# A mixture-of-experts transformer layer: dense selection inside the first product, token weights carried with the rows, results loaded five batches ahead

### Which function is being tuned?

```python
x = x + attention(layernorm(x), W_K, W_Q, W_V, W_O)   # causal
n = layernorm(x)
gates = softmax(n @ gate_w, axis=-1)
topk_g, topk_i = jax.lax.top_k(gates, 2)
tok_w = topk_g.sum(axis=-1)
sel = (topk_i[:, :, None] == jnp.arange(8)[None, None, :]).any(axis=1)
h = gelu(einsum('nd,edh->enh', n, w1) + b1[:, None, :], approximate=False)
y = einsum('enh,ehd->end', h, w2) + b2[:, None, :]
x = x + einsum('end,ne,n->nd', y, sel, tok_w)
```

### What does the change do?

- The mask product is gone. Instead, the selection is added to the first layer's sum in PSUM as one more product: 0 for a chosen expert, -2^60 for another, so that Gelu gives 0.
- The `up` products rotate over four banks instead of two, and the second dense batch accumulates in two other banks than the first.
- Each sorted row carries two words, the token's weight and its row; the block's output is multiplied by the weight where it was copied. Combining a batch then is two plain additions, on two tiles of tokens at once.
- The rows of `token_y` are laid out so that one partition's 8 rows of a batch lie behind each other; one load of 1 MB takes the place of two of 512 KB. There are five buffers instead of two.
- The rows of padding are written earlier, and the scatters wait for the weights.

```diff
...
@@ -117,11 +118,11 @@
     NBLK = 2 * NS * SEQ // GB + NE - 1
     SPARE_ROWS = (NE - 1) * GB
     NROWS = NE * REGION + SPARE_ROWS
-    NXG, NYG, NROUTE = 4, 10, 14
+    NXG, NYG, NROUTE, NGOT = 4, 10, 14, 5
     TAB, TAB_ALL = 21, 24
 
 
-    xs = nc.dram_tensor("grouped_x", [NROWS, D + 1], F32, kind="Internal").ap()
+    xs = nc.dram_tensor("grouped_x", [NROWS, D + 2], F32, kind="Internal").ap()
     ys = nc.dram_tensor("token_y", [2 * NS * SEQ + (2 * NE - 1) * GB, D], F32, kind="Internal").ap()
 
     def weight_slot(e):
...
@@ -233,7 +233,9 @@
         yg = ([done_pt[:, 2 * GB + i * 2 * D:2 * GB + (i + 1) * 2 * D] for i in range(4)]
               + [v_sb[:, t, SEQ:2 * SEQ] for t in range(NT)] + [pt_sb[:, 1, r, SEQ:2 * SEQ] for r in range(2)])
         v_flat = v_sb[:, :, :].rearrange("p t f -> p (t f)")
-        got = [v_sb[:, 2 * i:2 * i + 2, :].rearrange("p a n -> p (a n)") for i in range(2)]
+        got = ([v_sb[:, 2 * i:2 * i + 2, :].rearrange("p a n -> p (a n)") for i in range(2)]
+               + [xnT[:, 1, :, :, :].rearrange("p r c n -> p (r c n)").bitcast(F32)]
+               + [w_part(3, r).bitcast(F32) for r in range(2)])
 
         def rank_space(r):
             if r >= NS:
@@ -251,9 +253,8 @@
         start_bank = end_bank = [aux_bank, z_bank]
 
         q_bank = [pt_bank[0] if pair == 0 else kq_bank for pair in range(NPAIR * NB)]
-        up_bank = [kq_bank, pt_bank[0]]
-        mask_bank = [pt_bank[1], z_bank]
-        y_bank = sc_bank[0:2]
+        up_bank = [kq_bank, pt_bank[0], pt_bank[1], z_bank]
+        y_bank = [sc_bank[0:2], [sc_bank[2], aux_bank]]
         selT_bank = aux_bank
         xgT_bank = sc_bank[0:2]
         hg_bank = [kq_bank[:, 0:GB], sc_bank[2][:, 0:GB]]
...
@@ -310,10 +311,9 @@
         SELT_IN = 6
         GATES_AT, SELECT_AT, SELT_AT = 0, 1, 3
 
-
-
-        PIECES = [(r, t) for r in range(NS) for t in range(NT)]
-        PIECES_AT = {6: (1, 1), 7: (1, 2), 8: (1, 2), 9: (1, 1), 10: (1, 2), 11: (1, 2), 12: (1, 1), 13: (1, 2), 14: (1, 2)}
+        PIECES = [(r, half) for r in range(NS) for half in range(2)]
+        PIECES_AT = {6: 1, 7: 1, 8: 2, 9: 1, 10: 1, 11: 1, 12: 2, 13: 2, 14: 1}
+        FIRST_RESULT_AT = {10: (0, 1), 11: (2, 3)}
 
         TABLES_IN = (6, 7, 8, 9, 10)
 
...
@@ -394,17 +394,19 @@
                 sp.wait_ge(pad_set, 2)
                 for e in experts:
                     end = sp.value_load(tab_end[0:1, e:e + 1], min_val=e * REGION, max_val=e * REGION + NS * SEQ)
-                    sp.dma_start(xs[bass.ds(end, GB), 0:D].rearrange("(s p) d -> p s d", p=P),
-                                 zeros.unsqueeze(1).broadcast_to([P, 2, D])).then_inc(d_pad, 16)
-                    sp.dma_start(xs[bass.ds(end, GB), D:D + 1].rearrange("(s p) d -> p s d", p=P),
+                    sp.dma_start(xs[bass.ds(end, GB), 0:D + 1].rearrange("(s p) d -> p s d", p=P),
+                                 zeros.unsqueeze(1).broadcast_to([P, 2, D + 1])).then_inc(d_pad, 16)
+                    sp.dma_start(xs[bass.ds(end, GB), D + 1:D + 2].rearrange("(s p) d -> p s d", p=P),
                                  pad_route[:, 2 * e:2 * e + 2].unsqueeze(2),
                                  allow_slow_non_contiguous=True).then_inc(d_pad, 16)
 
-            for pair in range(2, NPAIR * NB - 3):
+            for pair in range(2, NPAIR * NB - 5):
                 duplicate(pair)
             pad(range(0, NE // 2))
+            duplicate(NPAIR * NB - 5)
+            pad(range(NE // 2, NE))
+            duplicate(NPAIR * NB - 4)
             duplicate(NPAIR * NB - 3)
-            pad(range(NE // 2, NE))
 
             sp.wait_ge(z_ready, NPAIR * (NB - 1) + HALF)
             for a in range(NT):
@@ -427,8 +429,8 @@
                 if j >= NROUTE:
                     old = j - NROUTE
                     sp.wait_ge(d_yg[old % NYG], 32 * (old // NYG + 1))
-                sp.dma_start(route[:, j % NROUTE, :].bitcast(F32).unsqueeze(2),
-                             xs[bass.ds(row, GB), D:D + 1].rearrange("(p s) d -> p s d", s=2),
+                sp.dma_start(route[:, j % NROUTE, :, :].bitcast(F32),
+                             xs[bass.ds(row, GB), D:D + 2].rearrange("(p s) d -> p s d", s=2),
                              allow_slow_non_contiguous=True).then_inc(d_xg[j % NXG], 16)
 
             def load_w1_again(parts):
@@ -461,22 +463,20 @@
                              x_tiles(b, 0, NT).rearrange("p (t d) -> p t d", t=NT)).then_inc(d_out, 16)
 
             def load_results(r):
-                need(sp, got_used, r - 1)
-                for k in range(2):
-                    at = (k * NS + r) * SEQ
-                    sp.dma_start(got[r % 2][:, k * NT * D:(k + 1) * NT * D].rearrange("p (t d) -> p t d", t=NT),
-                                 ys[at:at + SEQ, :].rearrange("(t p) d -> p t d", p=P)).then_inc(d_got[r % 2], 16)
+                need(sp, got_used, r - NGOT + 1)
+                sp.dma_start(got[r % NGOT], ys[r * 2 * SEQ:(r + 1) * 2 * SEQ, :].rearrange("(p n) d -> p (n d)", p=P))\
+                  .then_inc(d_got[r % NGOT], 16)
 
             for i in range(NYG):
                 sp.wait_ge(d_yg[i], 32 * len(range(i, NBLK, NYG)))
-            load_results(0)
-            load_results(1)
+            for r in range(NGOT):
+                load_results(r)
             for r in range(NS):
                 sp.wait_ge(got_used, r + 1)
-                if r + 2 < NS:
-                    load_results(r + 2)
+                if r + NGOT < NS:
+                    load_results(r + NGOT)
                 store_result(r)
-                if r == 2:
+                if r == NS - 3:
                     sp.wait_ge(res_ready, 2)
                     store_result(NS)
             for u in range(2):
@@ -544,13 +544,13 @@
             def scatter(r, sent):
 
                 if sent[0] == SENT[0]:
-                    pool.wait_ge(route_step, routed(r, SLOTS))
+                    pool.wait_ge(route_step, routed(r, WEIGHTS))
                 for t, k in sent:
                     if t == 0:
 
                         need(pool, d_scatter, 16 * NT * (2 * r + k))
-                        pool.iota(xn[:, :, D:D + 1].bitcast(I32), [[P, NT], [0, 1]], base=(k * NS + r) * SEQ,
-                                  channel_multiplier=1).then_inc(route_set, 1)
+                        pool.iota(xn[:, :, D + 1:D + 2].bitcast(I32), [[1, NT], [0, 1]], base=r * 2 * SEQ + k * NT,
+                                  channel_multiplier=2 * NT).then_inc(route_set, 1)
                         pool.wait_ge(route_set, 2 * r + k + 1)
                     pool.indirect_dma_start(xs, bass.IndirectOffsetOnAxis(ap=index[:, t, k:k + 1], axis=0),
                                             xn[:, t, :], None).then_inc(d_scatter, 16)
@@ -604,7 +604,7 @@
                 pool.wait_ge(yg_ready, j + 1)
                 pool.wait_ge(d_xg[j % NXG], 32 * (j // NXG + 1))
                 for i in range(2):
-                    pool.indirect_dma_start(ys, bass.IndirectOffsetOnAxis(ap=route[:, j % NROUTE, i:i + 1], axis=0),
+                    pool.indirect_dma_start(ys, bass.IndirectOffsetOnAxis(ap=route[:, j % NROUTE, i, 1:2], axis=0),
                                             yg[j % NYG][:, i * D:(i + 1) * D], None).then_inc(d_yg[j % NYG], 16)
 
             pool.wait_ge(moe_w_hi, 5)
...
@@ -826,12 +826,12 @@
                 for e in range(NE):
                     n = m * NE + e
                     act.wait_ge(up_ready, n + 1)
-                    need(act, h_sel_ready, n - 1)
-                    act.activation(h_sb[e % 2], up_bank[e % 2][:, :], ACT.Gelu, bias=b1_sb[:, weight_slot(e):weight_slot(e) + 1])\
+                    need(act, h_lo_ready, n - 1)
+                    act.activation(h_sb[e % 2], up_bank[n % 4][:, :], ACT.Gelu, bias=b1_sb[:, weight_slot(e):weight_slot(e) + 1])\
                        .then_inc(h_ready, 1)
-                    act.wait_ge(h_sel_ready, n + 1)
+                    act.wait_ge(h_ready, n + 1)
                     need(act, y_ready, n - 1)
-                    act.activation(h_hi[e % 2], h_sel[e % 2], ACT.Copy).then_inc(h_hi_ready, 1)
+                    act.activation(h_hi[e % 2], h_sb[e % 2], ACT.Copy).then_inc(h_hi_ready, 1)
                     if m == 0 and e == SELT_AT:
                         selT_copy(1)
 
@@ -1029,14 +1029,15 @@
                     link(dve.tensor_scalar(sel_pad[:, :, 0:2 * NE].rearrange("p t (r e) -> p t r e", r=2),
                                            rank.unsqueeze(2).broadcast_to([P, NT, 2, NE]), 1.5, None, ALU.is_lt))
 
+                    link(dve.tensor_scalar(sel_pad[:, :, 2 * NE:3 * NE], rank, 1.5, -KEEP_OUT, ALU.is_gt, ALU.mult))
+
             def token_weights(r):
 
                 link = linker(r, WEIGHTS)
                 chosen = sel[:, :, :].bitcast(F32) if r < NS else sel_pad[:, :, 0:NE]
                 link(dve.tensor_tensor(gate[:, :, :], gate[:, :, :], chosen, ALU.mult))
-                if r == 0:
```

(132 more changed lines are left out.)

### Where does the old version spend its time?

One profiled execution on the slowest core, in us unless ns is written; L12 is line 12 of the kernel. 1 busy time (PEld: TensorE's weight loads), 2 busy tenths in 40 slices (PEclk: granted clock), 3 DMA queues, 4 the chain that ended last, 5 costly groups with the idle time before them and its releaser, 6 DMA issues.

```text
span 1063.7 us, 19773 instructions
## 1 busy us (share of the span) xinstructions
PE 1022.4 (96%) x6352; PEld 810.0 (76%) x6352; DVE 722.1 (68%) x2251; ACT 775.3 (73%) x1991; POOL 416.6 (39%) x688
## 2 busy tenths in 40 slices
PE   8899999999999999999999999999999998999987
PEld 4677777777777787777777877777777766799876
DVE  5656556667677657666766767676766586487676
ACT  5787877877887778776868687878777778566532
POOL 3333323333632254325433353336323635377700
PEclk9999999999999999999999999999999999899988
DMA  6811111111221121112211121112111253478365
GB/s 217 228 40 41 40 41 40 41 41 41 66 55 25 36 70 51 40 41 66 55 40 41 35 66 40 40 41 80 40 41 41 80 149 93 106 200 220 104 207 198
DMA packets 64053, 83.48 MB, mean 78 GB/s; under 512 B 19152, under 2 KB 51472, under 8 KB 63952
## 3 DMA queue, kind: packets, MB, share of 16 engines
q1 hardware_dynamic: 58672, 67.78, 24.6%
q0 software_dynamic: 5280, 14.45, 3.8%
HBM read 26.03 MB, written 22.58 MB: 46 GB/s over the span
## 4 chain that ended last, share of the span: by engine, by line
PE 72%; DVE 9%; POOL 5%; ACT 5%; issue 4%; DMA 3%; SPq 1%; POOLq 0%; DVEq 0%; ACTq 0%
PE aux_bank L1305 16%; PE kq_bank L1305 15%; PE sc_bank L1358 12%; PE z_bank L1390 12%; PE pt_bank L1372 11%; POOL token_y L607 4%; DVE s_sb L924 2%; ACT pt_sb L674 2%; DMA v_sb<-token_y 2%; DVE q_stk L913 2%; POOL s_sb L535 1%; PE aux_bank L1401 1%; ACT s_sb L662 1%; PE aux_bank L1334 1%; DMA v_sb<-w 1%
## 5 line engine op out<-in xcount | busy, mean ns | idle before, releaser
L535 POOL TENSOR_SCALAR s_sb<-s_sb,row_inv 128x512 f32<-128x512 f32 x504 | 262.1, 538 | 515.5 <-DVE row_inv L933 513.9
L662 ACT ACTIVATE s_sb<-s_sb,neg_max 128x512 f32<-128x512 f32 (+3 forms) x512 | 282.2, 555 | 14.4 <-DVE neg_max L924 8.4
L924 DVE CUSTOM_DVE_ANT_0 s_sb<-sc_bank,mask 128x512 f32<-128x512 f32 (+3 forms) x512 | 220.3, 486 | 88.3 <-PE sc_bank L1358 87.9
L674 ACT ACTIVATE pt_sb<-pt_bank 128x512 f32<-128x512 f32 (+1 forms) x384 | 198.9, 518 | 58.9 <-PE pt_bank L1372 57.5
L1305 PE MATMUL kq_bank<-xnT,w_split 128*128 128x512 f32 x786 | 212.0, 405 | 2.5 <-DVE k_dup L903 1.8
L1372 PE MATMUL pt_bank<-ident,s_sb 128*128 128x128 f32 x1280 | 189.4, 279 | 19.0 <-ACT pt_sb L674 12.8
L1358 PEld LDWEIGHTS sc_bank<-k_dup,q_stk 128*128 128x128 f32 x1024 | 171.8, 189 | 28.1 <-issue 6.0
L1358 PE MATMUL sc_bank<-k_dup,q_stk 128*128 128x512 f32 (+3 forms) x1024 | 178.0, 316 | 3.3 <-issue 2.7
L1305 PEld LDWEIGHTS kq_bank<-xnT,w_split 128*128 128x128 f32 x786 | 138.4, 188 | 51.2 <-issue 13.8
L1372 PEld LDWEIGHTS pt_bank<-ident,s_sb 128*128 128x128 f32 x1280 | 140.5, 141 | 39.8 <-issue 25.4
L1390 PE MATMUL z_bank<-pt_sb,v_sb 128*64 128x512 f32 (+3 forms) x1024 | 167.0, 447 | 0.2 <-issue 0.2
(11 more groups left out here) (192 smaller groups left out, 1081.5 us busy)
## 6 DMA issues: line engine op xcount, KB each, us to landing
k_dup<-k_dup SPq DMA_DIRECT2D x128, 256.0 KB
xnT<-grouped_x SPq DMA_DIRECT2D x31, 256.0 KB
v_sb<-token_y SPq DMA_DIRECT2D x12, 512.0 KB, 5.6
x_sb<-x SPq DMA_DIRECT2D x8, 512.0 KB, 6.8
y<-x_sb SPq DMA_DIRECT2D x7, 512.0 KB, 6.4
grouped_x<-mask SPq DMA_DIRECT2D x8, 256.0 KB, 2.8
v_sb<-w SPq DMA_DIRECT2D x8, 256.0 KB, 4.2
grouped_x<-mask SPq DMA_DIRECT2D x1, 1792.0 KB, 12.7
```

The source lines that it names most:

```text
L535: last = pool.tensor_scalar(s, s, row_inv[:, head % 2, t:t + 1], 1.0, ALU.mult, ALU.mult)
L662: act.activation(s, s, ACT.Exp, bias=neg_max[:, head % 2, t:t + 1], scale=-1.0, accum_out=row_sum[:, head % 2, t:t + 1]).then_inc(exp_done, 1)
L674: act.activation(pt_sb[:, pair % 2, head % 2, at:at + width], pt_bank[n % 2][:, 0:width], ACT.Copy)\
L924: dve.tensor_tensor_reduce(out=s_sb[:, head % 2, S_AT[t]:S_AT[t] + n], in0=sc_bank[unit][:, at:at + n], in1=mask[:, SEQ - n:SEQ], scale=-S ...
```

### How long did it take before?

| | before |
|---|---|
| median of three runs | 1066.54 us |
| the profiled execution: its time, its span | 1065.42 us, 1063.7 us |
| busy: PE, DVE, ACT, POOL | 1022.4, 722.1, 775.3, 416.6 us |
| last `down` of the chain of waits (12 products) | starts 1056.43, takes 2.94 us |
| last VectorE instruction ends | 1061.05 us |
| load of 512 KB of results, issue to landing | 5.6 us |
| store of 512 KB, store of 256 KB | 6.4 us, 2.2 us |
| idle of TensorE before L1590, waiting for DVE x_sb L1264 | 3.9 us |

### What was expected?

VectorE after 1019.3 was summed as 10 x 0.65 + 16 + 1.7 = 24.5, to 1043.8; at most 2.9, 1.7 and 2.2 more gave about 1051. TensorE as limit gave near 1047. Predicted 1051 us, range 1045 to 1058.

### What happened to the run time?

Faster: a run takes 1.5% less time than it did.

The changed kernel takes 1049.04 us, the median of four runs (1048.57 to 1050.17), against 1065.87 us for the kernel before, also the median of four (1062.51 to 1067.84): a ratio of 0.9847, 95% interval 0.982 to 0.9874. The predicted time was 1051 us.

A forecast was written before the change was run, and what follows sets the result against it.

The forecast's parts named there:

- Its sum for TensorE: Dense units at the end: 2.7 us apart from 1000.8, unit 15 split at 1041.3, end near 1047.
- VectorE as the limit: Last 55 us: VectorE's work after the first results at 1019.3 takes 24.5 us, to 1043.8; end about 1051 at most.
- The 6.5 us of mask products: VectorE, dense units: removing the mask products saves about 10 x 0.65 = 6.5 us.
- the 6 us of smaller pieces: VectorE, combining batches: 48 small operations (22 us) become 24 additions of 128x512 (16 us).
- nothing from the attention part: Attention part: weights come one step before the scatters, the extra word adds no waiting instruction; no effect expected.
- The loads: Last 55 us: waits for later batches' loads (6 us and 7 us of transfer) go, with five batches requested at once.
- the way to no gain: After 1013: results and output at 216 GB/s need 49 us, time 1066 us; within 0.5% 0.05, slower 0.02.
- The other banks: Second dense batch: separate banks take away TensorE's wait for the first dense result; no separate size given.

### Why was the prediction right?

**The main cause.** Before the change, the dense units that keep TensorE busy at the end shared VectorE's fixed order with the pieces of the other six batches, and those pieces waited for loads that could be asked for only when one of two buffers was free. TensorE waited 6.8 us for VectorE in the dense part, and around the longest wait its granted clock was 0.82 and then 0.58. The change let TensorE run without a wait from 994 to 1041, at 1.00. With only the two buffers put back, the part from the first block scatter to the end grew from 123.9 to 130.9 us; with the buffers, a VectorE step between Gelu and the high part, the single pair of banks and the small pieces all put back it took 136.5 us, as against 135.7 us before the change, and the kernel took 1062.98 us, a ratio of 0.9986 (0.9968 to 1.0004) to the kernel before. So these four together account for the 11.8 us gained there, and the depth of the loads is the largest of them: 7.0 us alone, against 2.4, 1.3 and 1.8 us. The remaining 3.5 us of the profiled span were gained before that scatter.

**The time was right, by two errors that cancel.** The prediction gave 1051 us from a span of 1047 to 1051; measured were 1049.04 us and a span of 1048.4 us. Its sum for TensorE let the dense units begin where they did before the change, with the first low part at 1000.8, and go on at 2.7 us each to 1041.3. In the trace they began 3.6 us earlier, since attention and the blocks were done earlier, and took 4.0 us longer, to 1041.7. That the two are of the same size is luck. Behind the last low part's start the kernel took 6.7 us, where the prediction had 5.7 us.

**VectorE as the limit was wrong.** The prediction counted VectorE's work behind the first load, 24.5 us, and took it for one of two possible limits, the later one. The operations had the durations it used (0.68 to 0.69 us for 128x512), but it let them begin at 1019.3, and they began at 1015.4, since the loads were asked for at 1010.4 instead of 1013.5. In the dense stage VectorE waited 14.9 us for ScalarE's high parts, and TensorE waited for VectorE 0.3 us, before the last unit. The 6.5 us of mask products and the 6 us of smaller pieces that it credited were worth 2.4 and 1.8 us, as the kernels with only a step in the mask product's place, or only the small pieces, put back show: the rest lay in time in which VectorE had to wait anyway.

**TensorE was the limit, and its pace was mis-sized.** The prediction took 2.7 us a unit from the first five intervals of the kernel before. In those the pipeline was still filling: `up` of three units runs before the first `down` (in the changed kernel, too, the low parts of units 0 to 5 span 13.7 us). A full unit takes 1.39 + 0.23 + 1.42 = 3.04 us in the chain after the change. From the low part of unit 0 to that of unit 15 it takes 1041.7 - 997.2 = 44.5 us, where the prediction had 40.5 us, so it was 4.0 us short there. The kernel before already showed the full round, 3.05 us from one mask product to the next:

```profile
1023.81 0.39 PE L1578 MATMUL z_bank<-w_split,pick 128*128 128x512 f32 x1
1024.04 1.59 PE L1593 MATMUL sc_bank<-w_split,k_dup 128*128 128x256 f32 x12
1025.46 1.56 PE L1305 MATMUL kq_bank<-zT,w_split 128*128 128x512 f32 x6
1026.86 0.39 PE L1578 MATMUL pt_bank<-w_split,pick 128*128 128x512 f32 x1
```

**A term was missed.** The prediction expected nothing from the attention part. It asked about the weights and the extra word in each row, and didn't mention the new place of the padding rows or what stood behind them in the same queue. Before, the loads of w1 were issued at 870.6, behind the padding rows, and ScalarE's longest wait for them was 4.2 us; after, they were issued at 866.0 and the wait was 0.3 us. All that follows came 3.5 us earlier. With only the padding rows late again the kernel took 1053.57 us (1050.16 to 1055.36), a wait of 4.6 us came back, and in its profile the blocks began 4.9 us later than in the changed kernel. Counted from the last batch's scatter, the blocks begin after 95.3 to 96.0 us in the six kernels with early padding rows and after 98.8 and 100.5 us in the two with late ones. The size is known only as 3 to 5 us. The kernel with the four other parts put back had the early padding and yet was just 1.0 us below the kernel before in the medians; the interval of its ratio reaches down to 0.9968, which leaves room for 3 us but not for 5.

**The loads were right, and the way to no gain did not come.** The prediction said that the waits for later loads go, and they did: VectorE waited 0.8 us for results in place of 4.9 us. Its strongest way to no gain was that results and output would move at the 216 GB/s of one early stretch, which would have given 1066 us. With five loads asked for at once they moved at 423 and 415 GB/s in the two stretches behind 1013 us. The Trainium skill, in "DMA: Bandwidth & Descriptors", section Specifications, gives 435 GB/s as the ceiling of the fabric, and these rows stay under it. The same section of the Trainium skill gives about 358 GB/s as the limit of memory for one core, which it works out as a stack's 716 GB/s divided by its two cores. This kernel runs on one core, and that limit didn't bind: between 1013 and 1019, when loads from DRAM were all that moved, the rate was 423 GB/s. No run here shows the rate with both cores at work.

**The other banks** did take away TensorE's wait for the first dense result, as predicted, but this was a symptom: with one pair of banks and everything else changed the wait was 1.0 us and the kernel took 1050.39 us. Before the change it was 3.5 us because VectorE came late to that result, with pieces of other batches ahead of it, and behind it the granted clock was 0.58 for 6 us. With two buffers, the VectorE step and the small pieces put back beside the single pair of banks, that wait was 4.3 us again.

### What carries over to other kernels?

When an engine with a fixed order mixes work that waits for loads with work that feeds another engine, the depth of the loads can be worth more than the work itself, as here (7.0 us against 2.4 and 1.8 us): count when each load can be asked for, not only when the buffer is needed. Operations removed from an engine that then waits anyway return a fraction of their time. Take the pace of the next limit from a stretch in which it does its full round. And when transfers are moved in a queue, look at what stands behind them.

### What did the runs show of the hardware?

Multiplying by a weight for each row on the way out of PSUM cost nothing over the copy. The timelines of VectorE, first before and then after the change, with the output of a block:

```profile
987.36 0.69 DVE L1212 COPY v_sb<-pt_bank 128x512 f32<-128x512 f32 x1
```

```profile
986.43 0.68 DVE L1216 TENSOR_TENSOR v_sb<-pt_bank,route 128x512 f32<-128x512 f32 x1
```

A load of 1 MB took from 4.9 us to 12.7 us from issue to landing in the changed kernel, where six of them were issued between 1010.4 and 1019.0. The load of the sixth batch took 9.6 us there, asked for at 1019.0, and 9.4 us with two buffers, asked for at 1032.2. So the late load cost time because VectorE stood waiting for it, and not because it was slower.
